# Two transposed score matmuls ahead of two score matmuls for the maxima, in every slot

## The diff under test

On TensorE's queue, the slot's first maxima matmul goes from ahead of the two transposed matmuls to behind them. The second stays where it was, behind the turn of the maxima in the slots that have one. The queues of the other engines are as they were.

```diff
                     for b, g in turned:
                         if b == 0:
                             shift_turn(b, g)
-                    for b, m in stream(z, T_MAX):
-                        scores_max(b, 2 * m)
                     for b, m in stream(z, T_ST):
                         if isinstance(b, int) and b == 0 and m == 0:
                             pe.wait_ge(s["kones"], 1)
                         scores(b, m)
+                    for b, m in stream(z, T_MAX):
+                        scores_max(b, 2 * m)
                     for b, g in turned:
                         if b > 0:
                             shift_turn(b, g)
```

## What the kernel has to compute

```python
def _attention(x, W_q, W_k, W_v, W_o):
    ...
    attn = jax.nn.softmax(scale * jnp.einsum('bnqd,bnkd->bnqk', q, k), axis=-1)
    o = jnp.einsum('bnqk,bnkd->bnqd', attn, v)
    ...
a_alpha = (t @ attn_alpha_w.T)[:, None, :]
x = x + a_alpha * _attention(_ada_rmsnorm(x, t, attn_gamma_w, attn_beta_w), W_q, W_k, W_v, W_o)
f_alpha = (t @ ffn_alpha_w.T)[:, None, :]
return x + f_alpha * _swiglu(_ada_rmsnorm(x, t, ffn_gamma_w, ffn_beta_w), gate_w, hidden_w, out_w, out_b)
...
u = h @ up_w.T
val, gate = jnp.split(u, 2, axis=-1)
h = val * jax.nn.gelu(gate, approximate=False)
hq = h + jax.lax.stop_gradient(act_quant(h) - h)
...
y = hq @ wq.T
return y + x
```

## Where the time went without the edit

| | |
|---|---|
| median time | 1071.16 us |
| time of the profiled execution | 1072.51 us |
| its span | 1070.5 us |
| TensorE (PE) busy | 1026.9 us, 96% |
| VectorE (DVE) busy | 750.0 us, 70% |
| ScalarE (ACT) busy | 579.1 us, 54% |
| GpSimd (POOL) busy | 371.5 us, 35% |
| chain that ended last | PE 82%, DVE 7%, issue 4%, DMA 3% |
| mean granted TensorE clock | 0.988 |

### Its profile

One profiled execution on the slowest core, in us unless ns is written; L12 is line 12 of the kernel. 1 busy time (PEld: TensorE's weight loads), 2 busy tenths in 40 slices (PEclk: granted clock), 3 DMA queues, 4 the chain that ended last, 5 costly groups with the idle time before them and its releaser, 6 DMA issues.

```text
span 1070.5 us, 19384 instructions
## 1 busy us (share of the span) xinstructions
PE 1026.9 (96%) x6775; PEld 717.9 (67%) x6775; DVE 750.0 (70%) x1519; ACT 579.1 (54%) x1288; POOL 371.5 (35%) x437
## 2 busy tenths in 40 slices
PE   7889999999999999999999999989989999999997
PEld 6333457756766775676577657745868788888775
DVE  5766876687678667766866786676647786756775
ACT  5466775576567557756766675565652332322221
POOL 2710142423343342324333342212333443534331
PEclk9899999999999999999999999999999999999999
DMA  8324132023113212411331222030311111011211
GB/s 270 110 68 125 58 110 80 22 84 121 32 50 102 79 30 65 147 43 32 96 100 32 66 91 80 25 102 3 100 55 31 60 54 37 30 46 55 59 50 39
DMA packets 81311, 75.94 MB, mean 71 GB/s; under 512 B 13008, under 2 KB 79576, under 8 KB 81216
## 3 DMA queue, kind: packets, MB, share of 16 engines
q1 hardware_dynamic: 79184, 72.82, 22.0%
q10 hardware_dynamic: 2032, 1.90, 0.6%
HBM read 53.29 MB, written 21.39 MB: 70 GB/s over the span
## 4 chain that ended last, share of the span: by engine, by line
PE 82%; DVE 7%; issue 4%; DMA 3%; POOL 2%; ACT 1%; SPq 0%; POOLq 0%; DVEq 0%; ACTq 0%
PE gen L1240 32%; PE core L1240 13%; PE pvb L1371 11%; PE core L1330 9%; PE core L1359 8%; DVE negmax L996 4%; PE gen L1590 2%; PE gen L1315 1%; PE pvb L1582 1%; PE pvb L1379 1%; DMA shift_d<-shift 1%; DMA parts_d<-qk 1%; PE gen L1411 1%; POOL v L699 0%; PE gen L1562 0%
## 5 line engine op out<-in xcount | busy, mean ns | idle before, releaser
L996 DVE TENSOR_REDUCE negmax<-core 128x1 f32<-128x512 f32 x512 | 339.8, 686 | 160.2 <-PE core L1330 159.6
L775 ACT ACTIVATE p<-core 128x512 f32<-128x512 f32 x512 | 278.9, 599 | 117.5 <-PE core L1359 116.2
L1240 PE MATMUL gen<-hs,wgh 128*128 128x256 f32 x1536 | 218.7, 292 | 0.5 <-POOL hs L573 0.5
L1240 PEld LDWEIGHTS gen<-hs,wgh 128*128 128x128 f32 x1536 | 193.8, 189 | 35.9 <-issue 10.9
L1330 PE MATMUL core<-kst,qst 96*128 96x512 bf16 x512 | 198.5, 390 | 15.6 <-DVE negmax L996 12.7
L1240 PE MATMUL core<-wup,hp 128*128 128x512 f32 x768 | 190.1, 396 | 2.0 <-POOL hp L691 2.0
L631 POOL TENSOR_TENSOR a<-a 128x256 fp32r<-128x256 f32 x128 | 95.1, 743 | 271.9 <-ACT a L793 269.3
L1240 PEld LDWEIGHTS core<-wup,hp 128*128 128x128 f32 x768 | 139.7, 188 | 30.2 <-issue 2.0
L1359 PE MATMUL core<-qst,kst 99*128 99x512 bf16 x512 | 156.7, 384 | 2.8 <-DMA qst<-shift_d 1.4
L1371 PE MATMUL pvb<-p,v 128*32 128x512 f32 x1024 | 125.5, 608 | 0.0
L1240 PE MATMUL gen<-wout,a 128*128 128x256 f32 x768 | 113.7, 284 | 1.4 <-DVE h L990 0.7
(11 more groups left out here) (166 smaller groups left out, 1214.8 us busy)
## 6 DMA issues: line engine op xcount, KB each, us to landing
qst<-parts_d SPq DMA_DIRECT2D x192, 64.0 KB, 2.3
kst<-parts_d SPq DMA_DIRECT2D x187, 64.0 KB, 2.3
parts_d<-qk SPq DMA_DIRECT2D x30, 384.0 KB, 2.8
xr<-in_x_dram SPq DMA_DIRECT2D x8, 512.0 KB, 4.0
x_d<-x SPq DMA_DIRECT2D x8, 512.0 KB, 3.2
xa<-x_d SPq DMA_DIRECT2D x32, 128.0 KB, 2.3
v<-x_d SPq DMA_DIRECT2D x32, 128.0 KB, 2.2
out_dram<-v SPq DMA_DIRECT2D x32, 128.0 KB, 1.7
```

The source lines that it names most:

```text
L775: act.activation(p32[:, ring(b, m), k * S:(k + 1) * S], stb[k], ACT.Exp, scale=SCALE).then_inc(s["exp_"], 1)
L996: dve.tensor_reduce(negmax[:, n // TT, n % TT:n % TT + 1], smb[n % 2], AX_X, ALU.max, negate=True).then_inc(s["smax"], 1)
L1240: last = pe.matmul(out_, l, r, start=start and i == 0, stop=stop and i == len(passes) - 1, **kw)
```

## Timing with the edit

The edit cost 0.81% of the run time.

The changed kernel took 1080.05 us (median of 5 runs, 1078.99 to 1086.02), the kernel before beside it 1070.58 us (5 runs): 9.5 us more, a ratio of 1.0081 with a 95% interval of 1.0055 to 1.0107. The change made the kernel slower. The profiled execution has a span of 1078.4 us, 7.9 more than before.

What follows compares the result with a forecast made beforehand. The prediction took TensorE to bound the kernel, busy for 96% of the span. Seven passes of two short-slot places gave 7 x 0.86 = 6.0 us, with nothing net added elsewhere: 1077.0 us, range 1071.0 to 1083.0 us.

Steps and rivals of the forecast that it cites:

- TensorE bounds the kernel: Whole kernel: TensorE is busy for 96% of the span; from 130 to 740 us it waits only 6.2 us for reductions.
- The reduction starts 0.44 us later: Behind the transposed pair, first maxima matmul and reduction start 0.44 us later; the 0.63 us wait at 502.57 grows about 0.43.
- Two places a pass: Short slots ending each batch's feed-forward work: two waits grow, 0.86 us a pass, 6.0 us over seven passes.
- In a long slot nothing changes: Slots with projections or gate matmuls behind the scores: VectorE has room, so no change in time.
- The opening and the shift chains: Opening batch's short slots and later-starting shift chains may add 1 to 4 us; spare time may offset it; nothing net added.
- The other side: Waits mostly on a slot's first maxima matmul: transposed pair fills 0.44 us of each of 10, near 1067 us; faster 0.14.
- The sum: Whole kernel: 7 x 0.86 = 6.0 us lost in short slots, nothing net elsewhere, giving 1077.0 us; slower by over 0.2%: 0.66.

Runs made afterwards that it cites:

- the change once more: The changed kernel run again unedited, beside the half-delay kernel on the same chip, against the kernel before: 1080.25 us against 1072.36, ratio 1.0066.

## Review

### Why the prediction was right in its direction and mechanism, and which terms were off

The main cause of the measured outcome: the first of a slot's two reductions on VectorE starts 0.43 us later, and in the short slots at the end and start of a pass VectorE can't make that up, so TensorE waits longer for a reduction. In one pass, slots 29 to 4 take 18.41 us instead of 17.33. Five runs show it. With the new order only in the short slots the whole loss was there (1082.54 us against 1072.32); with it only in the long slots there was none (1071.7 us). With the first maxima matmul between the two transposed ones, half as late, the loss was 3.5 us instead of 7.9 on the same chip, and slots 29 to 4 took 17.77 us. And with reductions of half the length, in the same pass, the old and the new order took 16.80 and 16.99 us for these slots, and the whole kernels were 2.8 us apart instead of 9.5. What the change cost outside the passes, in the opening, wasn't separated from the clock.

- **TensorE bounds the kernel, and a wait on it at a short slot goes straight into the time.** Right for the short slots, not for the whole: from slot 29 to slot 4, seven times, the change took 7.4 us more than the kernel before (7.5 in a second trace), and the six long stretches between gave 2.9 of it back.
- **The reduction starts 0.44 us later, and the 0.63 us wait in slot 30 grows by about 0.43.** Right: the first reduction came 0.86 us after its slot's start instead of 0.43, and the wait grew to 1.07 us. VectorE's queue keeps its order: the second reduction's scores had been there since about 506.2 us, and it started at 507.37, behind the slot's two products. The Trainium skill, page "TensorE: Matmul & The Clock Gate", section "Architectural detail: the array is 16× 32×32, not 1× 128×128", says the same of it: "ACT/DVE are strict FIFO"; the trace agrees.
- **Two places a pass, 0.86 us.** Mis-sized: there are three, 0.45, 0.32 and 0.32 us. The one left out is slots 3 and 4, where a second maxima matmul already waited 0.21 us before and now waits 0.37.
- **In a long slot nothing changes.** Wrong in size: in one pass the long part got 0.30 us shorter (78.29 against 78.59 us), 0.03 us in a slot of gate matmuls; why wasn't tried. In two of the passes it got 0.72 and 1.08 us shorter, as the kernel before waited there 0.67 and 0.68 us for the shifts and the change didn't. So the net is 0.55 us a pass over six passes (0.58 in a second trace) and not 0.86.
- **The opening and the shift chains may add 1 to 4 us, and spare time may take it back.** Not settled for the opening: slot 29 of the first pass started 2.9 us later in one trace of the change and 0.7 us earlier in the other (119.47 and 115.92 us against 116.59), with more and with fewer half-speed stretches than the kernel before. Past the opening, TensorE's waits for the shifts fell from 1.4 us to none.
- **The other side, that the waits fall mostly on the first maxima matmul and would be filled, to some 1067 us.** Its condition held: all ten waits listed for the kernel before, 6.2 us, are ahead of a slot's first maxima matmul. The 0.63 us wait in slot 30, of the weight load for a second maxima matmul, isn't among them. The gain didn't come: in slot 1 that first load waits 0.29 us instead of 1.12, but the transposed pair now ahead of it waits 0.24 and 0.40 us for exponentials, and VectorE's reductions start 0.44 us later in slot 31, so the second maxima matmul of slot 1 gets its bank 4.02 us after the start of slot 31 (515.13 - 511.11) instead of 3.64 (509.20 - 505.56).
- **The sum, 5.8 us over the time then known, and 9.5 measured.** The six passes gave 3.3 to 3.5 us of it where the forecast's seven gave 6.0. The step that is missing is the granted clock. Over 103 timed executions of the kernels named here, each with its time and mean granted clock, a least-squares fit with one constant for each kernel and one common slope gives 0.84 us for 0.001 of mean granted clock, and at equal clock (0.987) 1072.9 us for the kernel before, 1078.8 us for the change: 5.9 us. That it is so near the 5.8 forecast is luck: some 2.5 us of it, by subtraction, fall outside the six passes, where the forecast added nothing net. By the same fit the first maxima matmul between the two transposed ones costs 3.7 us, the new order in short slots alone 9.4, in long slots alone -1.9. The change's 15 executions had a mean clock of 0.985, 44 of the kernel before 0.987; that is some 1.5 us more, and the rest of the 9.5 is in the interval. Whether the change brings a lower clock or those executions merely had it isn't settled: with the same change a second trace had 0.993.

### What to carry to other kernels

When two producers share an engine's queue, try first the one whose consumer has the longest remaining work in that stretch: in this kernel VectorE needed its scores 0.43 us earlier more than ScalarE needed its own. That is one case, and other kernels weren't tried. Cost a reorder slot by slot, at the shortest slots, and ask at each which reduction or copy ends the wait; a long slot hid the delay here. Read such a loss from the starts of successive slots: TensorE's listed waits for the reductions fell from 6.2 to 5.7 us while the kernel lost 0.55 us a pass. And read several passes: the one read first lost 0.78 us, two others 0.11 and 0.36.

### What the runs showed of the hardware that was not expected

The granted clock of TensorE goes with most of the spread: 44 executions of the kernel before ran from 1068.95 to 1077.88 us, at mean clocks from 0.992 down to 0.982. In the first stretch with scores its mean was 0.92 in the trace of the kernel before and 0.90 in the first of the change, by the table of windows of each (columns: window, length, busy time, matmuls, clock, DMA share, GB/s):

```profile
28.00:130.00 102.00, 89.79 (x454) 0.92 0.30 94
```

```profile
28.00:133.00 105.00, 93.19 (x449) 0.90 0.29 91
```

The trace's clock records hold only two shares in all runs, 1.0 and 0.5 (2.4 and 1.2 GHz). The first trace of the change has a half-speed stretch from 78.3 to 81.8 us that the trace before hasn't, and the same sixteen values matmuls took 3.13 us there instead of 1.92:

```profile
76.57 0.28 PE L1349 MATMUL gen<-ident,negmax 128*16 128x128 f32 x1 [1.38 <-DVE ug L1027]
...
77.64 1.92 PE L1371 MATMUL pvb<-p,v 128*32 128x512 f32 x16
```

```profile
76.69 0.28 PE L1349 MATMUL gen<-ident,negmax 128*16 128x128 f32 x1 [1.76 <-DVE ug L1027]
...
77.76 3.13 PE L1371 MATMUL pvb<-p,v 128*32 128x512 f32 x16
```

```profile
76.07 0.28 PE L1349 MATMUL gen<-ident,negmax 128*16 128x128 f32 x1 [1.77 <-DVE ug L1027]
...
77.14 1.92 PE L1371 MATMUL pvb<-p,v 128*32 128x512 f32 x16
```

The three fences are from the timelines of the kernel before, of the change and of the change once more. TensorE had idled 1.76 us shortly before the half-speed stretch, where in the kernel before it had idled 1.38 us. That idle time alone didn't bring it: the change once more idled 1.77 us at the same place and kept the full clock. The Trainium skill, page "TensorE: Matmul & The Clock Gate", section "What's actually happening", says that the clock is half or full by how busy the engine has been; the two shares in the records agree.

The gate matmuls of a long slot ran 0.03 us shorter behind the two maxima matmuls than behind a transposed and a maxima matmul. The gain was there in both traces of the change (78.29 and 78.32 us from slot 5 to 29 of one pass, against 78.59), with half reductions (77.97 against 78.29) and with the new order in the long slots alone (78.38), and missing with the first maxima matmul between the transposed ones (78.71). Its cause wasn't tried.
